# A mixture-of-experts kernel whose first-product weights are brought by DMA within SBUF instead of by a VectorE copy

**Trace summary.** One profiled execution on the slowest core, in us unless ns is written; L12 is line 12 of the kernel. 1 busy time (PEld: TensorE's weight loads), 2 busy tenths in 40 slices (PEclk: granted clock), 3 DMA queues, 4 the chain that ended last, 5 costly groups with the idle time before them and its releaser, 6 DMA issues.

```text
span 265.3 us, 6651 instructions
## 1 busy us (share of the span) xinstructions
PE 196.0 (74%) x1505; PEld 189.4 (71%) x1505; DVE 148.9 (56%) x570; ACT 125.9 (47%) x375; POOL 111.4 (42%) x146
## 2 busy tenths in 40 slices
PE   0472918649163299999999999429999999999910
PEld 0262918548162199899999999419999999999910
DVE  0499678565855236765656566213656565656410
ACT  0586463656130045556565656205656565656500
POOL 7000037173652714445454545600554545454540
PEclk9996565757755569999999999957999999999995
DMA  5999003021120555566644521124553343311000
GB/s 156 281 385 348 18 25 108 32 93 71 60 101 20 149 160 174 162 176 202 198 147 131 184 86 46 49 62 123 146 153 102 103 113 102 97 33 37 30 6 0
DMA packets 26420, 30.96 MB, mean 117 GB/s; under 512 B 4931, under 2 KB 21638, under 8 KB 26385
## 3 DMA queue, kind: packets, MB, share of 16 engines
q1 hardware_dynamic: 21264, 19.68, 26.1%
q0 software_dynamic: 4576, 10.66, 11.5%
q10 hardware_dynamic: 544, 0.22, 0.3%
HBM read 17.22 MB, written 14.52 MB: 120 GB/s over the span
## 4 chain that ended last, share of the span: by engine, by line
PE 70%; DVE 15%; DMA 4%; issue 2%; ACT 2%; SPq 1%; POOL 1%; POOLq 0%; ACTq 0%; DVEq 0%
PE ps L842 27%; PE ps L856 26%; PE ps L779 5%; PE ps L834 3%; PE ps L769 3%; PE ps L787 2%; DVE hT_all L549 2%; DVE inst L534 2%; DMA tile_in<-rows 2%; DMA emb<-in_L_cond_subj_emb_dram 2%; DVE hT_all L552 1%; DVE Z L668 1%; DMA rows<-tile_in 1%; SPq L259 1%; PE ps L796 1%
## 5 line engine op out<-in xcount | busy, mean ns | idle before, releaser
L477 ACT ACTIVATE hid<-ps,B 128x128 f32<-128x128 f32 x304 | 87.4, 367 | 84.1 <-PE ps L842 83.9
L842 PE MATMUL ps<-hT,w_tile 128*128 128x128 f32 x608 | 84.4, 284 | 0.8 <-DVE hT L731 0.6
L856 PE MATMUL ps<-W,hid 128*128 x608 | 81.0, 276 | 0.6 <-ACT hid L477 0.6
L842 PEld LDWEIGHTS ps<-hT,w_tile 128*128 128x128 f32 x608 | 77.2, 199 | 1.7 <-issue 1.3
L856 PEld LDWEIGHTS ps<-W,hid 128*128 128x128 f32 x608 | 74.7, 193 | 1.0 <-issue 1.0
L368 POOL DMA_INDIRECT out_dram<-tile_in x38 | 37.3, 982 | 46.4 <-DVE tile_in L720 46.0
L350 POOL DMA_INDIRECT rows<-H x32 | 31.4, 982 | 56.4 <-DVE H L597 47.8
L360 POOL DMA_INDIRECT rows<-tile_in x38 | 37.6, 990 | 40.8 <-DVE tile_in L720 40.2
L715 DVE TENSOR_TENSOR y<-ps,B 128x128 f32<-128x128 f32 x76 | 22.2, 292 | 46.8 <-PE ps L856 46.8
L708 DVE COPY w_tile<-W 128x512 f32 x76 | 32.5, 427 | 15.9 <-issue 8.3
L779 PE MATMUL ps<-w_router,hT_all 128*128 128x8 f32 x64 | 14.2, 360 | 25.1 <-DVE hT_all L552 25.1
(11 more groups left out here) (166 smaller groups left out, 119.8 us busy)
## 6 DMA issues: line engine op xcount, KB each, us to landing
tile_in<-rows SPq DMA_DIRECT2D x76, 130.5 KB, 2.2
H<-in_x_dram SPq DMA_DIRECT2D x4, 512.0 KB, 4.7
W<-in_L_cond_exp_w_dram SPq DMA_DIRECT2D x1, 2048.0 KB, 9.4
rows<-filling SPq DMA_DIRECT2D x14, 130.5 KB
rows<-filling SPq DMA_DIRECT2D x1, 783.0 KB
rows<-tile_in POOLq DMA_INDIRECT x38, 2.9
out_dram<-tile_in POOLq DMA_INDIRECT x38, 2.3
B<-in_L_cond_exp_b_dram SPq DMA_DIRECT2D x1, 512.0 KB, 11.1
```

Of the source, the lines that this page charges most:

```text
L477: last = act.activation(hid[:, i % 2, c, :], pHid[i % 2][:, c // 2, c % 2, :], ACT.Relu, bias=B1[:, bass.ds(b[i] + c, 1)])
L842: last = mm(pHid[i % 2][:, c // 2, c % 2, :], w1_tile[:, i % 4, c * P:(c + 1) * P], hT[:, i % 2, :], start=True, stop=True)
L856: last = mm(pY[i % 2], hid[:, i % 2, c, :], W2[:, bass.ds(w + c * D, D)], start=(c == 0), stop=(c == FC - 1))
```

**Timings so far.**

| what | value |
|---|---|
| median of 3 executions | 268.46 us (268.18 to 270.17) |
| the profiled execution's own time | 267.3 us |
| its span | 265.3 us |
| PE busy | 196.0 us (74%) |
| DVE busy | 148.9 us (56%) |
| ACT busy | 125.9 us (47%) |
| POOL busy | 111.4 us (42%) |
| q1, the hardware DMA queue: share of 16 engines | 26.1%, 19.68 MB |
| mean granted TensorE clock | 0.85 |

**Task.**

```python
h = layernorm(x) * ln_g + ln_b                       # x: 128 x 32 x 128
h_norm = (h - m_t) * rsqrt(v_t + 1e-08)              # over the 32 steps
gamma, beta = split(style_net(subj_emb[ids]))        # per sequence
h_flat = (h_norm * softplus(gamma) + beta).reshape(-1, 128)      # 4096 tokens
gates, idx = top_k(softmax(h_flat @ router_w), 2)    # 8 experts, two each
gates = gates / gates.sum(-1, keepdims=True)
hid = relu(einsum('nd,edf->nef', h_flat, exp_w1) + exp_b1)       # f = 512
eout = einsum('nef,efd->ned', hid, exp_w2) + exp_b2
y = einsum('ned,ne->nd', eout, combine)              # combine holds the gates
return x + y.reshape(x.shape)
```

**Change tried.**

`w1_tile` grows from four blocks to six. The VectorE copy of each tile goes; SyncE instead issues a DMA of 128 x 512 fp32 (256 KB) from W1 to `w1_tile`, both in SBUF. In the first class the loop issues the rows of tile i+8 and then the weight block of tile i; in the second, six blocks come first and later blocks two tiles behind the rows. `fill(0)` stays between the row loads of tiles 9 and 10, but weight blocks 0 and 1 now stand ahead of it and block 2 behind row load 10. VectorE still reads the expert's number for the bias of the second layer.

```diff
+W1_RING = 6
+ROWS_AHEAD = 8
-        w1_tile = sb("w1_tile", [P, 4, FF])
+        w1_tile = sb("w1_tile", [P, W1_RING, FF])
...
+            def load_w1(i):
+                r = sp.value_load(expert_of[0:1, i:i + 1], min_val=0, max_val=(E - 1) * FF)
+                if i >= W1_RING:
+
+                    sp.wait_ge(hid_ps, 2 * (i - W1_RING + 1))
+                sp.dma_start(w1_tile[:, i % W1_RING, :], W1[:, bass.ds(r, FF)]).then_inc(w1_loaded[i % W1_RING], 16)
+
+            def load_first(i):
+                if i in [0, *TILES_BY[:-1]]:
+                    p = [0, *TILES_BY].index(i)
+                    for q in range(p * SQ, (p + 1) * SQ):
+                        sp.wait_ge(sent[q], 16 * QUAD)
+                    if p == 2:
+                        fill(0)
+                    if p == SETS - 1:
+                        sp.wait_ge(filled, 16 * (CE + 1))
+                load(i)
...
+            sp.wait_ge(w1_in, 16)
             sp.wait_ge(tiles_ready, 1)
-            for p in range(SETS):
-                for q in range(p * SQ, (p + 1) * SQ):
-                    sp.wait_ge(sent[q], 16 * QUAD)
-                if p == SETS - 1:
-                    sp.wait_ge(filled, 16 * (CE + 1))
-                for i in range(TILES_BY[p - 1] if p else 0, TILES_BY[p]):
-                    load(i)
-                if p == 1:
-                    fill(0)
+            for i in range(-ROWS_AHEAD, NA):
+                if i + ROWS_AHEAD < NA:
+                    load_first(i + ROWS_AHEAD)
+                if i >= 0:
+                    load_w1(i)
             fill(1)
...
             sp.wait_ge(filled, 16 * (CLASSES * CE + 1))
+            for i in range(NA, NA + W1_RING):
+                load_w1(i)
             for n in range(RING):
                 sp.wait_ge(returned[n], uses(n, NA))
             for i in range(NA, NT):
                 load(i)
+                if W1_RING <= i - NA - 2:
+                    load_w1(i - 2)
+            load_w1(NT - 2)
+            load_w1(NT - 1)
...
-            def weights(i, k):
-                w = dve.value_load(expert_of[0:1, i:i + 1], min_val=0, max_val=(E - 1) * FF)
-
-                V.tensor_copy(w1_tile[:, k % 4, :], W1[:, bass.ds(w, FF)]).then_inc(weights_ready, 1)
-                return w
+            def expert_at(i):
+                w[i] = dve.value_load(expert_of[0:1, i:i + 1], min_val=0, max_val=(E - 1) * FF)
...
             def first_product(i):
                 if i >= 2:
                     pe.wait_ge(hid_sb, i - 1)
-                pe.wait_ge(weights_ready, i + 1)
+                pe.wait_ge(w1_loaded[i % W1_RING], 16 * (i // W1_RING + 1))
                 pe.wait_ge(tile_sb, i + 1)
```

More of the change, by code:

```diff
@@ L210, in conditional_moe_kernel @@
             sem(n) for n in ("tile_ps", "tile_sb", "hid_ps", "hid_sb", "y_ps", "y_sum", "y_sb"))
-        weights_ready = sem("weights_ready")
+        w1_loaded = [sem(f"w1_loaded{n}") for n in range(W1_RING)]
         to_bias = sem("to_bias")
@@ L700, in _ @@
             tiles_out(0)
-            dve.wait_ge(w1_in, 16)
             dve.wait_ge(b2_in, 16)
-            def weights(i, k):
-                w = dve.value_load(expert_of[0:1, i:i + 1], min_val=0, max_val=(E - 1) * FF)
-                V.tensor_copy(w1_tile[:, k % 4, :], W1[:, bass.ds(w, FF)]).then_inc(weights_ready, 1)
-                return w
-            w = {0: weights(0, 0)}
+            w = {}
+            def expert_at(i):
+                w[i] = dve.value_load(expert_of[0:1, i:i + 1], min_val=0, max_val=(E - 1) * FF)
+            expert_at(0)
             def sum_y(n):
@@ L734, in _ @@
                         if is_tile(i + 1):
-                            w[i + 1] = weights(i + 1, (i + 1) % RING)
+                            expert_at(i + 1)
                     if i - 2 in tiles:
@@ L838, in first_product @@
                     pe.wait_ge(hid_sb, i - 1)
-                pe.wait_ge(weights_ready, i + 1)
+                pe.wait_ge(w1_loaded[i % W1_RING], 16 * (i // W1_RING + 1))
                 pe.wait_ge(tile_sb, i + 1)
                 for c in range(FC):
-                    last = mm(pHid[i % 2][:, c // 2, c % 2, :], w1_tile[:, i % 4, c * P:(c + 1) * P], hT[:, i % 2, :], start=True, stop=True)
+                    last = mm(pHid[i % 2][:, c // 2, c % 2, :], w1_tile[:, i % W1_RING, c * P:(c + 1) * P], hT[:, i % 2, :], start=True, stop=True)
                     if c % 2 == 1:
```

**Forecast.** TensorE bounds the kernel before; the change makes SyncE's queue the limit. 268.5 + 25 (first class) + 6 (second class) = 299, taken as 298 us for overlapping waits, range 284 to 312; slower by over 1%: 0.93.

**After the run.** The kernel now needs 14.6% more time.

| what | before | after |
|---|---|---|
| median of the runs on one chip | 268.81 us (268.18 to 270.17) | 308.28 us (307.62 to 308.90) |
| the profiled execution's own time | 267.3 us | 308.43 us |
| its span | 265.3 us | 306.5 us |
| PE busy | 196.0 us (74%) | 205.1 us (67%) |
| DVE busy | 148.9 us (56%) | 116.7 us (38%) |

The ratio is 1.146, 95% interval 1.141 to 1.151: the kernel is 39.5 us slower. VectorE's 32 us of copies are gone, as intended, and nothing of them came off the time.

What follows compares the result with a forecast made beforehand.

Steps and rivals of the forecast that it cites:

- VectorE's copies: Weight copy per tile, 427 ns, done in TensorE's shadow; taking away 32.5 us of copies gives almost nothing back.
- The queue: SyncE queue, first class: 1.1 us an issue, two per tile 2.2 us against TensorE's 1.90, so it becomes the limit.
- The start of the first class: Third weight block lands at 114.6 us, behind row loads and seven fills; tile 2's product, before at 98.0, starts +16.6 us.
- The growth up to the class's end: First class, to tile 29: every tile costs 2.2 instead of 1.90 us, 27 x 0.3 = +8 us.
- TensorE would lead again: First class after tile 29: row loads are through, TensorE sets the pace; +25 us at the end of the class.
- The second class: After the head start is used up in eleven tiles, twenty more at 0.3 us per tile cost +6 us.
- head start of weight blocks: Second class: six blocks issued early; block 44 lands some 3.4 us before needed, eaten up in eleven tiles.
- The one microsecond taken off for overlapping waits: Whole kernel: a few waits may overlap, so 298 us instead of the summed 299.
- The way to the other side: SyncE issues pipeline, two under 1.9 us, fill passes quickly; about 267 us. Chance within 1%: 0.04, faster by over 1%: 0.03.

**Why the prediction was right, and what it sized too small.**

The main cause of the 39.5 us is the time that SyncE's instructions take to issue a DMA. The change put a second issue per tile on its queue, and a pair, a row load and a weight load, takes 2.3 us when undisturbed and 2.39 us on average, against 1.90 us of TensorE work per tile. The number that shows it: with the bytes of each weight DMA cut to a sixteenth the kernel took 308.58 us, the same as the changed kernel's 308.28; with the bytes kept and the weight DMA issued from a fixed address, without the register read ahead of it, a pair took 1.6 us, TensorE set the pace again and the kernel took 288.65 us. That gives back 19.6 of the 39.5 us. Most of the rest is the late start of the first class (15.3 us in that run), which is also the time of the issues that stand ahead of its third weight block.

Point by point:

- VectorE's copies were said to be in TensorE's shadow. Right: its busy time fell by 32.2 us, and nothing of that showed in the time. In the run with the fixed address TensorE set the pace without any copies, and its second class, from the first transpose to the last matmul, took 76.4 us against 75.9 before.
- The queue was said to become the limit, at 1.1 us an issue and 2.2 us a pair. Right in kind, too small in size: 1.05 us to issue after a row load, 1.25 after a weight load, whose own instruction lasts 0.50 us instead of 0.34, and now and then a longer gap. The rate had been taken from the row loads alone: a term read from DMAs of another kind.
- The start of the first class: +16.6 us was forecast for tile 2's product, +16.3 measured. The queue could be counted: nine rows, a block, a row, a block, seven fills, a row, at the rates of the trace before.
- The growth up to the class's end: +8 forecast, 12.2 measured. This is the mis-sized term: 27 tiles at 2.39 - 1.90 = 0.49 us make 13, not 8. That TensorE would lead again from about tile 29 was right: from tile 28 to the class's last it fell only 0.6 us further behind.
- The turn between the classes was not in the sum; it cost 2.9 us. The second fills were now issued at 188.00, at the end of the class, instead of at 146.49, and the six weight blocks of the next class behind them at 198.04, after SyncE had waited 2.0 us for the fills to land, so that the row loads started 8.5 us after TensorE had ended the class instead of 5.5. With all fourteen fills issued by ScalarE the row loads started after 5.8 us, and the kernel took 301.64 us.
- The second class: +6 forecast, 9.7 measured, with the same too small pace. Its head start of weight blocks lasted about as long as described; in the windows of the changed kernel (stretch, length, busy time of PE, PEld, DVE, ACT, POOL, granted clock, DMA share, GB/s) TensorE is busy without a gap from 216 to 240 us, and for 44.6 of 50 us behind it:

```profile
216.00:240.00 24.00, 24.00 (x214) 23.65 (x213) 9.01 (x36) 14.58 (x52) 11.60 (x12) 1.00 0.60 194
240.00:290.00 50.00, 44.56 (x369) 41.34 (x367) 16.49 (x66) 24.22 (x86) 20.81 (x22) 1.00 0.61 198
```

- The sum of 298 us was thus 10 us short of 308.3, inside the range of 284 to 312. The missing parts are 4.2 (pace, first class), 2.9 (turn) and 3.7 (second class), less 0.3 at the start: 10.5 of the 41.2 us by which TensorE ends later in the traces. The one microsecond taken off for overlapping waits went the wrong way. The range, 14 us to either side, covered what these terms missed.
- The way to the other side, issues that overlap so that two cost less than 1.9 us, did not come: reads, register work and issue of each DMA follow one another in the trace.

One reading of the sum would mislead. The 16 us of late start look like a cost that a better order wins back. With the rows loaded two tiles ahead instead of eight, TensorE's first product started 7.1 us sooner, and the kernel took 310.03 us: the queue reached the second class's rows at 205.79 us instead of 206.24. While the queue was the limit, the time of its issues ahead of the turn set the end, not their order. Where TensorE set the pace, in the run with the fixed address, the late start did stay in the time.

What two pages of the Trainium skill say bears on this. In the Trainium skill, "DMA: Bandwidth & Descriptors", the section "Issuing engines are not separate DMA queues" says that spreading DMAs over engines saves only sequencer time, "which is usually small relative to the DMA itself". Here it was the limit: an issue took 1.05 to 1.25 us against 2.3 us to landing, and moving fourteen of them to ScalarE saved 6.6 us. In the Trainium skill, "Perfetto Trace Analysis", the section "What "DMA-bound" means" names the issuing sequencer as one of the bounds and recommends large descriptors against it. The bound is the one seen here; but the size made no difference, 16 KB or 256 KB a DMA (128 or 2,048 bytes per partition).

Left open: why the pairs average 2.39 us where most take 2.30. The trace shows where the 2.5 us of the 27 pairs lie: register reads that last up to 0.56 us instead of 0.27 make 1.7 of them, and after two reads SyncE paused for another 0.36 and 0.39 us. Why those reads are slower is not known. With a sixteenth of the bytes the average is no smaller (2.42 us), so the DMA traffic of the weights is not the reason. With the fills on ScalarE it was 2.49 us: there the 54 issuing instructions of the 27 pairs last 25.1 us together instead of 22.7, one of them 1.57 us, also unexplained.

**What to carry to other kernels.**

Price a DMA whose address comes from a register by the spacing of such issues in the trace, reads and register work with it, and multiply by the number per tile: a queue that stands in no row of busy times can be the next limit. Before work is moved to a queue, compare that sum with the period of the bounding engine (here 2.3 to 2.4 against 1.90 us); a copy in that engine's shadow (427 ns here) was not worth an issue. When the queue is the limit, take issues off it or shorten each one; smaller transfers and a better order of the same issues gave nothing here.

**What the runs showed of the hardware.**

- The SyncE instruction that issued a 128-partition DMA within SBUF lasted 0.50 us for 2,048 bytes per partition and 0.50 us for 128, that of a row load from DRAM (1,044 bytes a row) 0.34 us. With a fixed address the first lasted 0.47 us. Why it is longer than that of a row load was not looked into.
- Reading one number from SBUF into a SyncE register had a median of 0.27 us, and some 0.15 us of register work followed it; leaving both out brought the weight issue from 1.05 to 0.40 us behind the row issue. In the Trainium skill, "DMA: Bandwidth & Descriptors", the section "Latency and other measured facts" gives a floor of about 600 ns for such a load; the records here are shorter (262 ns at least), and the 0.65 us that went with the read and its register work is nearer to it. In this case the measurement stands.
- A weight block landed after a median of 2.3 us in the changed kernel, with 2.3 us a pair and a DMA share of 0.70 from 120 to 180 us, and after 3.7 us in the run with the fixed address, where pairs came every 1.6 us until the queue had to wait and the share was 0.76. That run also read one and the same block each time; which of these makes the landing later was not separated.
- 256 KB more per tile within SBUF, at 225 GB/s in all from 120 to 180 us, left the matmuls of the first product at 289 ns against 284 in the changed kernel, the slower ones after TensorE's waits among them.
